# The routed experts' first projection made with the weights stationary, so that its tile comes out turned

## The diff under test

The first projection takes the weights as the stationary operand and the turned rows as the moving one, so its output tile has the hidden units on the partitions, as the second projection wants it. `turn_hidden` and its two PSUM banks are gone. The stationary weights of a tile's expert are first copied by VectorE from the resident array `wup` into `wnow` (two buffers by two halves), one tile ahead. The bias is now one value per partition and group of 128 hidden units, broadcast along the slots, and is loaded in that layout. GELU reads the biased sum in SBUF and writes one of two sets of buffers.

```diff
--- before.py
+++ after.py
@@ -1208,7 +1208,7 @@
             sb = lambda name, shape, dt=F32: weights.enter_context(nc.sbuf_tensor(name, shape, dt))
             e["wup"], e["wdn"] = sb("wup", [P, DC, E, F]), sb("wdn", [P, E, FC, D])
-            e["bup"], e["bdn"] = sb("bup", [P, E, F]), sb("bdn", [P, E, D])
+            e["bup"], e["bdn"] = sb("bup", [P, E, FC]), sb("bdn", [P, E, D])
             e["expert_of"] = sb("expert_of", [P, COLS], I32)
             e["row_of"] = sb("row_of", [P, COLS], I32)
             e["dest_of"] = sb("dest_of", [P, COLS], U32)
@@ -1334,7 +1334,8 @@
                         if q:
                             copy_turned(q - 1, expert[q - 1])
                     copy_turned(RING - 1, expert[RING - 1])
-                act.dma_start(a["bup"][:, :, :].rearrange("p e f -> p (e f)"), a["b_up"].rearrange("e f -> (e f)").partition_broadcast(P)).then_inc(a["w_loaded"], 16)
+                act.dma_start(a["bup"][:, :, :].rearrange("p e f -> p (e f)"), a["b_up"].rearrange("e (f p) -> p (e f)", p=P),
+                              allow_slow_non_contiguous=True).then_inc(a["w_loaded"], 16)
                 act.dma_start(a["bdn"][:, :, :].rearrange("p e f -> p (e f)"), a["b_down"].rearrange("e f -> (e f)").partition_broadcast(P)).then_inc(a["w_loaded"], 16)
                 act.wait_ge(lg_ready, 1)
@@ -1542,14 +1543,15 @@
         ident, expert_of, row_of, dest_of, wup, wdn, bup, bdn = (a[n] for n in ("ident", "expert_of", "row_of", "dest_of", "wup", "wdn", "bup", "bdn"))
         HALF = F // 2
         rows = [sb(f"x_rows{k}", [P, D]) for k in range(2)]; rows_t = sb("x_rows_t", [P, DC, P])
-        pre = [sb(f"x_pre{h}", [P, HALF]) for h in range(2)]
-        act_t = [sb(f"x_act{h}", [P, HALF]) for h in range(2)]
+        wnow = [[sb(f"x_wnow{k}{h}", [P, DC, HALF]) for h in range(2)] for k in range(2)]
+        pre = [sb(f"x_pre{h}", [P, FC // 2, P]) for h in range(2)]
+        act_t = [[sb(f"x_act{k}{h}", [P, FC // 2, P]) for h in range(2)] for k in range(2)]
         y = [sb(f"x_y{k}", [P, D]) for k in range(2)]
         row_now = [sb(f"x_row_now{k}", [P, 1], I32) for k in range(2)]; dest_now = [sb(f"x_dest_now{k}", [P, 1], U32) for k in range(2)]
         rt_ps, y_ps = ps("x_rt_ps"), ps("x_y_ps")
-        up_ps = [ps(f"x_up_ps{h}") for h in range(2)]; at_ps = [ps(f"x_at_ps{h}") for h in range(2)]
-        turned, rows_ready, up_ready, pre_ready, act_turned, act_ready, y_ready, y_done = (
-            sem(n) for n in ("turned", "rows_ready", "up_ready", "pre_ready", "act_turned", "act_ready", "y_ready", "y_done"))
+        up_ps = [ps(f"x_up_ps{h}") for h in range(2)]
+        turned, rows_ready, w_ready, up_ready, pre_ready, act_ready, y_ready, y_done = (
+            sem(n) for n in ("turned", "rows_ready", "w_ready", "up_ready", "pre_ready", "act_ready", "y_ready", "y_done"))
         loaded, y_stored = ([sem(f"{n}{k}") for k in range(2)] for n in ("loaded", "y_stored"))
         y_free, pool_step, pool_passed = sem("y_free"), sem("pool_step"), sem("pool_passed")
@@ -1564,6 +1566,7 @@
                 sp.sem_inc(pre_ready, 2)
                 sp.sem_inc(act_ready, 2)
                 sp.sem_inc(y_done, 1)
+                sp.sem_inc(y_ready, 2)
                 sp.sem_inc(y_free, 2)
                 sp.wait_ge(a["w_loaded"], 16 * (3 * E + 2))
@@ -1617,48 +1620,39 @@
                         last = pe.transpose(rt_ps[:, c * P:(c + 1) * P], rows[k][:, c * P:(c + 1) * P], ident[:, :])
                     last.then_inc(turned, 1)
-                def up(n, x):
+                def up(n, k):
                     pe.wait_ge(rows_ready, n + 2)
                     for h in range(2):
+                        pe.wait_ge(w_ready, n * 2 + h + 1)
                         pe.wait_ge(pre_ready, n * 2 + h + 1)
-                        for c in range(DC):
-                            last = pe.matmul(up_ps[h][:, :], rows_t[:, c, :], wup[:, c, bass.ds(x, 1), h * HALF:(h + 1) * HALF].rearrange("p e f -> p (e f)"),
-                                             start=c == 0, stop=c == DC - 1)
+                        for g in range(FC // 2):
+                            for c in range(DC):
+                                last = pe.matmul(up_ps[h][:, g * P:(g + 1) * P], wnow[k][h][:, c, g * P:(g + 1) * P],
+                                                 rows_t[:, c, :], start=c == 0, stop=c == DC - 1)
                         last.then_inc(up_ready, 1)
-                def turn_hidden(n):
-                    for h in range(2):
-
-                        pe.wait_ge(pre_ready, n * 2 + h + 3)
-                        pe.wait_ge(act_ready, n * 2 + h + 1)
-                        for f in range(FC // 2):
-                            last = pe.transpose(at_ps[h][:, f * P:(f + 1) * P], pre[h][:, f * P:(f + 1) * P], ident[:, :])
-                        last.then_inc(act_turned, 1)
-
-                def down(n, x):
+                def down(n, k, x):
                     pe.wait_ge(y_done, n + 1)
                     pe.wait_ge(act_ready, n * 2 + 4)
                     for f in range(FC):
                         h, g = divmod(f, FC // 2)
-                        last = pe.matmul(y_ps[:, 0:D], act_t[h][:, g * P:(g + 1) * P], wdn[:, bass.ds(x, 1), f, :].rearrange("p e n -> p (e n)"),
+                        last = pe.matmul(y_ps[:, 0:D], act_t[k][h][:, g, :], wdn[:, bass.ds(x, 1), f, :].rearrange("p e n -> p (e n)"),
                                          start=f == 0, stop=f == FC - 1)
                     last.then_inc(y_ready, 1)
                 turn(0, 0, 0)
-                up(0, expert(0))
+                up(0, 0)
                 turn(1, 1, 0)
-                turn_hidden(0)
                 with pe.Fori(0, LAST // 2) as it:
                     for k in range(2):
                         n = it * 2 + k + 1
-                        x_last, x = expert(n - 1), expert(n)
-                        up(n, x)
+                        x_last = expert(n - 1)
+                        up(n, 1 - k)
                         turn(n + 1, k, it + 1)
-                        down(n - 1, x_last)
-                        turn_hidden(n)
-                down(LAST, expert(LAST))
+                        down(n - 1, k, x_last)
+                down(LAST, LAST % 2, expert(LAST))
             @block.scalar
             def _(act):
@@ -1666,19 +1660,21 @@
                     act.wait_ge(turned, n + 3)
                     act.activation(rows_t[:, :, :].rearrange("p c t -> p (c t)"), rt_ps[:, 0:DC * P], ACT.Copy).then_inc(rows_ready, 1)
-                def gelu(n):
+                def gelu(n, k):
+
+                    act.wait_ge(y_ready, n + 1)
                     for h in range(2):
-                        act.wait_ge(act_turned, n * 2 + h + 1)
-                        act.activation(act_t[h][:, :], at_ps[h][:, :], ACT.Gelu_apprx_tanh).then_inc(act_ready, 1)
+                        act.wait_ge(pre_ready, n * 2 + h + 3)
+                        act.activation(act_t[k][h][:, :, :], pre[h][:, :, :], ACT.Gelu_apprx_tanh).then_inc(act_ready, 1)
                 copy_rows(0)
                 copy_rows(1)
-                gelu(0)
+                gelu(0, 0)
                 with act.Fori(0, LAST // 2) as it:
                     for k in range(2):
                         n = it * 2 + k + 1
                         copy_rows(n + 1)
-                        gelu(n)
+                        gelu(n, 1 - k)
             @block.vector
             def _(dve):
@@ -1686,24 +1682,40 @@
                     at = slice(n, n + 1) if isinstance(n, int) else bass.ds(n, 1)
                     return dve.value_load(expert_of[0:1, at], min_val=0, max_val=E - 1)
-                def add_up(n, x):
+                def stage_up(n, k, h, x):
+
+                    if not isinstance(n, int):
+                        dve.wait_ge(up_ready, n * 2 + h - 3)
+                    dve.tensor_copy(wnow[k][h][:, :, :], wup[:, :, bass.ds(x, 1), h * HALF:(h + 1) * HALF].rearrange("p c e f -> p c (e f)")).then_inc(w_ready, 1)
+
+                def add_up(n, h, x):
+                    dve.wait_ge(up_ready, n * 2 + h + 1)
+                    dve.wait_ge(act_ready, n * 2 + h + 1)
+                    dve.tensor_tensor(pre[h][:, :, :], up_ps[h][:, :].rearrange("p (f t) -> p f t", f=FC // 2),
+                                      bup[:, bass.ds(x, 1), h * FC // 2:(h + 1) * FC // 2].rearrange("p e f -> p (e f)").unsqueeze(2).broadcast_to([P, FC // 2, P]),
+                                      ALU.add).then_inc(pre_ready, 1)
+
+                def add_down(n, k, x):
+
+                    dve.wait_ge(y_free, n + 1)
+                    dve.wait_ge(y_ready, n + 3)
+                    dve.tensor_tensor(y[k][:, :], y_ps[:, 0:D], bdn[:, bass.ds(x, 1), :].rearrange("p e n -> p (e n)"), ALU.add).then_inc(y_done, 1)
+
+                for n in range(2):
+                    x = expert(n)
                     for h in range(2):
```

(22 more changed lines are left out.)

## The program it belongs to

```python
h = layernorm(x + o, g1, b1)
probs = jax.nn.softmax(h @ wg, axis=-1)
topv, topi = jax.lax.top_k(probs, K)                      # K = 2, E = 8
topv = topv / topv.sum(-1, keepdims=True)
w = (topv[..., None] * jax.nn.one_hot(topi, E, dtype=h.dtype)).sum(-2)
h1 = jax.nn.gelu(jnp.einsum('bsd,edf->ebsf', h, w1) + bb1[:, None, None, :])   # D 256 -> F 1024
y = jnp.einsum('ebsf,efd->ebsd', h1, w2) + bb2[:, None, None, :]               # F 1024 -> D 256
moe = jnp.einsum('ebsd,bse->bsd', y, w)
return layernorm(h + moe, g2, b2)
```

## Where the time went without the edit

| what | value |
|---|---|
| median of 3 executions | 2789.86 us (2786.05 to 2789.97) |
| the profiled execution's own time, and its span | 2787.81 us, 2786.1 us |
| mean granted TensorE clock (share of full) | 0.918 |
| TensorE busy in the span | 2379.2 us, 85% |
| VectorE, ScalarE, GpSimd busy | 58%, 49%, 33% |
| 2400 to 2640 us (within the expert loop): TensorE busy, granted clock | 240.00 of 240.00 us, 1.00 |
| the same stretch: weight loads, VectorE, ScalarE, GpSimd busy | 166.98, 54.54, 44.05, 70.94 us |
| pace of the loop: first to last pass of the first projection | 2093.5 to 2656.1 us, 71 tiles |

### Its profile

The page is one execution under the profiler, slowest core; times in us unless marked ns, Lnnn a source line. Parts: engine busy times, 40 slices in busy tenths (PEclk is TensorE's granted clock), DMA queues, the critical chain, the costliest instruction groups (busy, mean ns, idle before and its releaser), DMA issues. The chain is left out here.

```text
span 2786.1 us, 50106 instructions
## 1 busy us (share of the span) xinstructions
PE 2379.2 (85%) x16356; PEld 1522.5 (55%) x16357; DVE 1626.6 (58%) x4420; ACT 1375.7 (49%) x2430; POOL 906.8 (33%) x1769
## 2 busy tenths in 40 slices
PE   3888899999999999999999999985459999999920
PEld 1445555455555565666666666652456666766710
DVE  4768796676776676676766766764562222222248
ACT  3879764453443467777777777773201111111111
POOL 5455422122222232322322376662002323222221
PEclk7989999999999999999999999996559999999965
DMA  7878533152233345555455365561730011101134
GB/s 230 212 205 209 142 89 91 35 118 55 67 87 98 89 106 122 122 122 122 117 127 122 73 160 119 126 132 57 268 129 30 30 33 32 33 32 32 32 138 171
DMA packets 206180, 300.51 MB, mean 108 GB/s; under 512 B 24918, under 2 KB 144512, under 8 KB 199585
## 3 DMA queue, kind: packets, MB, share of 16 engines
q1 hardware_dynamic: 183808, 253.78, 35.9%
q10 hardware_dynamic: 15264, 26.22, 2.7%
q0 software_dynamic: 6912, 17.97, 2.1%
HBM read 205.57 MB, written 93.22 MB: 107 GB/s over the span
## 5 line engine op out<-in xcount | busy, mean ns | idle before, releaser
L1112 DVE TENSOR_REDUCE mx<-s_ps 128x2 f32<-128x512 f32 (+1 forms) x1024 | 657.3, 683 | 216.0 <-PE s_ps L870 141.3
L995 ACT ACTIVATE ex<-t_ps 128x512 f32<-128x512 f32 (+1 forms) x1280 | 684.2, 577 | 193.8 <-PE t_ps L901 149.3
L901 PE MATMUL t_ps<-qs,ks 123*128 123x256 bf16 x2048 | 362.0, 278 | 9.9 <-ACT ex L995 5.8
L926 PE MATMUL pv_ps<-ex,va 128*32 128x256 f32 (+1 forms) x5120 | 325.7, 381 | 2.3 <-POOL ex L1035 2.3
L989 ACT ACTIVATE qs<-tr_ps 27x2048 bf16<-27x2048 bf16 x128 | 239.2, 1869 | 144.7 <-PE tr_ps L883 142.0
L847 PE MATMUL pre_ps<-wexp,xt 128*128 128x512 f32 x512 | 265.6, 628 | 6.7 <-DVE moe L1176 2.6
L1626 PE MATMUL x_up_ps<-wup,x_rows_t 128*128 x568 | 257.8, 597 | 1.9 <-issue 1.3
L1645 PE MATMUL x_y_ps<-wdn,x_act 128*128 x1136 | 257.0, 379 | 0.9 <-ACT x_act L1672 0.9
L901 PEld LDWEIGHTS t_ps<-qs,ks 123*128 123x128 bf16 x2048 | 175.0, 99 | 142.2 <-ACT ex L995 64.7
L1692 DVE TENSOR_TENSOR x_pre<-x_up_ps,bup 128x512 f32<-128x512 f32 x142 | 98.2, 691 | 233.0 <-PE x_up_ps L1626 233.0
L1645 PEld LDWEIGHTS x_y_ps<-wdn,x_act 128*128 128x128 f32 x1136 | 210.3, 190 | 26.8 <-issue 1.2
(11 more groups left out here) (255 smaller groups left out, 3783.2 us busy)
## 6 DMA issues: line engine op xcount, KB each, us to landing
q_parts<-pq SPq DMA_DIRECT2D x128, 192.0 KB
qs<-q_parts SPq DMA_DIRECT2D x64, 384.0 KB, 5.0
qs<-q_parts SPq DMA_DIRECT2D x192, 128.0 KB, 5.9
k_parts<-pk SPq DMA_DIRECT2D x96, 192.0 KB
ks<-k_parts SPq DMA_DIRECT2D x96, 192.0 KB
ks<-k_parts SPq DMA_DIRECT2D x288, 64.0 KB
ks<-ctx_k_parts SPq DMA_DIRECT2D x64, 192.0 KB
ks<-ctx_k_parts SPq DMA_DIRECT2D x192, 64.0 KB
```

The source lines that it names most:

```text
L901: last = pe.matmul(dst[:, t * T:(t + 1) * T], key[0:ROWS, h, t * P:(t + 1) * P], qs[q_at][0:ROWS, h, :], start=True, stop=True)
L926: last = pe.matmul(pv_ps[i * VW:(i + 1) * VW, q0:T], val[:, t, k * QH + i, :], e, start=r == 0 and t == 0, stop=r == srcs - 1 and t == NT - 1,
L995: act.activation(ex[:, n % EXPS, 0:w], t_ps[n % 2][:, 0:w], ACT.Exp).then_inc(t_read, 1)
L1112: dve.tensor_reduce(dst, s_ps[n % S_BANKS][:, :].rearrange("p (a b) -> p a b", a=dst.shape[-1]), AX.X, ALU.max).then_inc(s_read, 1)
```

## Measured

The edit saved 1.7% of the run time.

The changed kernel takes 2736.99 us as the median of four executions (2731.57 to 2740.34); the kernel before, run beside it, takes 2787.95 us (2782.48 to 2789.97). The ratio is 0.9831, with a 95% interval of 0.9811 to 0.9852: 1.7% faster.

A forecast was written before the change was run, and what follows sets the result against it. TensorE, never waiting in the routed-expert loop, was taken as the bound. From 2,790 us, minus 53 (a tile gains 0.82 to 0.34 us, 58 to 24 us over 71 tiles), plus 5 for the bias: 2,742 us, range 2,722 to 2,776.

The forecast's parts named there:

- What bounds the loop: Routed-expert loop: TensorE never waits, each group starts where the last one's work is through; pace about 7.99 us a tile.
- The turns: TensorE in the expert loop: the hidden tile's eight turns leave, minus 0.87 us a tile, on the path.
- The short passes: First projection, 32 passes of 128 columns for 8 of 512: 3.49 us at 0.109 a pass (likelier), 3.97 at 0.124.
- The sum: Whole kernel: 2,790 minus 53 plus 5 gives 2,742 us, range 2,722 to 2,776; faster 0.90, within 0.2% 0.03.
- The weight copies: VectorE, off the path: two copies a tile at 1.2 us each, a tile ahead, beside 1.53 us of work; half idle.
- GpSimd's slack: GpSimd in the expert loop: it keeps about its slack after the change; no size given.
- The bias: Load before the loop, 8,192 pieces of 4 bytes: about 60 us hide it; 5 us counted for delay, including ScalarE's exponential.
- way to the other side: Bias load: pieces take over 120 us, loop begins 65 us later, time near 2,800 us; slower overall was given 0.07.

## Looking back

### Why the prediction was right

The cause of the gain: in the expert loop TensorE is nearly always busy (399.3 of the 400 us between 2110 and 2510 us in the changed kernel), and each of the 71 tiles lost eight 128x128 float32 transposes of the hidden tile, 0.87 us, against 0.13 us more for the first projection. The pace went from 7.98 to 7.25 us a tile, and the stretch from the first to the last pass of the first projection from 562.6 to 510.8 us. Putting eight transposes back in the changed kernel, with no engine waiting for them, brought the pace to 8.12 us and the kernel from 2737 to 2797 us, so it is the passes themselves and not the waits around them.

**What bounds the loop.** The prediction said TensorE, since each of its groups starts where the one before has run through. Held: in the changed kernel TensorE is busy for all 200 us between 2200 and 2400 us at a granted clock of 1.00.

**The turns.** The prediction took 0.87 us a tile off for the eight transposes, from their starts in the trace before. Held to the digit: put back, they cost 0.87 us a tile again.

**The short passes.** The first projection went from 8 passes of 512 columns a tile to 32 of 128. The prediction took 0.109 us a short pass as likelier, from the transposes, and 0.124 us as the other bound, from the gate projection's short passes. Measured is 0.112 us, a projection of 3.57 us against 3.44. With the rows stationary again (8 passes of 512 columns, no transposes) the pace was 7.11 us and the loop 9.2 us shorter, so this term is 9 us, where the prediction's bounds meant 4 to 38 us. Its reason held too: the weight load sets such a pass. With 64 in place of 128 moved columns a pass still took 0.110 us, and with 64 moved columns and 64 weight columns 0.060 us. A quarter of a long pass is 3.44 / 32 = 0.1075 us, so 128 moved columns take nearly as long as the load beside them. The Trainium skill, TensorE: Matmul & The Clock Gate, section LDWEIGHTS (loading the stationary operand), gives a load's time in ns as its number of columns over 1.2. An estimate from that is 107 ns for 128 columns and 53 ns for 64; the runs lie close above, at 110 and 60 ns.

**The sum.** A gain of 0.73 us a tile over 71 tiles is 52 us, where 53 us were forecast; the loop shows 51.8 us. That close a match is partly luck: the prediction's likelier pass price gives 58 us and its other bound 24 us, and the 53 us between them were not worked out. The time came out 5 us below the point forecast of 2742 us, inside its range of 2722 to 2776 us; 3.9 us of the gain between the two profiles lie ahead of the routing's last gate projection, where nothing was changed.

**The weight copies.** The prediction put them beside TensorE, at 1.2 us each, with VectorE left half idle. They are beside it: with the copies cut to two elements the pace stayed 7.25 us. Both sizes were off. VectorE's work before was 45.50 us in 200, 1.8 us a tile and not the 1.53 us that the prediction counted. A copy of 1,024 elements takes 0.69 us, while a two-operand instruction on as many takes 1.22 us:

```profile
L1522 DVE TENSOR_TENSOR r_ht<-r_row_at,r_lane_f 128x1024 f32<-128x1024 f32 x8 | 9.8, 1224 | 3.8 <-PE r_g_ps L1394 3.8
```

So VectorE is busy for 79.74 of 200 us in the changed kernel, and 60% idle. The Trainium skill, VectorE: DVE Perf Modes, section The perf-mode tier table (the rule you actually need), puts a float32 copy within SBUF at twice the base rate and a two-tensor operation at the base rate, and the trace agrees: 688 against 1,224 ns.

**GpSimd's slack.** This step failed. The prediction said that GpSimd keeps about its slack. GpSimd waits twice a tile, and only one of the waits is slack. The wait ahead of the gather is as long in both kernels (1.93 us before, 1.92 us after, on the mean of the tiles between 2120 and 2520 us), and it is the landing of the scatter ahead of it: in program order GpSimd waits for that landing first, and the next gather's column copy comes 2.7 to 3.3 us after the scatter's start in both. The profile of the kernel before names TensorE's turn of the rows as the releaser, which came at nearly the same time; with the transposes put back, at a pace of 8.12 us, the wait was 1.93 us as well and the scatter's landing was named. The slack is the wait ahead of the scatter, for VectorE's result. It fell from 1.94 to 1.04 us a tile: 0.73 us of that is the shorter pace, and 0.12 us the scatter's longer instruction. GpSimd's rows of the timeline in the kernel before:

```profile
2303.10 1.00 POOL L1589 DMA_INDIRECT expert_rows<-x_y,x_dest_now  x1 [0.92 <-POOL x_dest_now L1587]
2305.93 0.18 POOL L1579 COPY x_row_now<-row_of 128x1 int32 x1 [1.82 <-PE x_rt_ps L1617]
2309.99 0.18 POOL L1587 COPY x_dest_now<-dest_of 128x1 uint32 x1 [2.07 <-DVE x_y L1699]
```

GpSimd's rows of the timeline in the changed kernel:

```profile
2300.61 0.19 POOL L1582 COPY x_row_now<-row_of 128x1 int32 x1 [1.82 <-DMA expert_rows<-x_y,x_dest_now]
2301.62 1.00 POOL L1584 DMA_INDIRECT x_rows<-h_normed,x_row_now  x1 [0.82 <-POOL x_row_now L1582]
2303.70 0.18 POOL L1590 COPY x_dest_now<-dest_of 128x1 uint32 x1 [1.08 <-DVE x_y L1702]
2304.81 1.00 POOL L1592 DMA_INDIRECT expert_rows<-x_y,x_dest_now  x1 [0.92 <-POOL x_dest_now L1590]
2307.88 0.18 POOL L1582 COPY x_row_now<-row_of 128x1 int32 x1 [2.08 <-DMA expert_rows<-x_y,x_dest_now]
```

7.27 us from gather to gather, less 1.08 us, is a chain of 6.2 us (before, 7.98 less 1.94, so 6.0 us). The lost slack cost nothing yet. But with the first projection shortened to 2.08 us, by 64 moved columns and 64 weight columns a pass, TensorE began to wait for gathered rows and the pace stopped at 6.4 us.

**The bias.** The prediction allowed 5 us for 8,192 pieces of 4 bytes, either for a late landing or for a held-up exponential. It is the second, and 3.3 us: the transfer landed in 11.2 us, long before the loop, but the issue of the next one kept ScalarE for 9.12 us, and the routing's exponential started 3.3 us late. The transfer's size and time to landing, and ScalarE's queue over the whole kernel (packets, MB):

```profile
bup<-in_L_ffn_bb ACTq DMA_DIRECT2D x1, 32.0 KB, 11.2
...
q10 hardware_dynamic: 23328, 22.06, 2.6%
```

Read in one piece, the same 32 KB left the next issue at 0.84 us and gave the 3.3 us back. The prediction's way to the other side, in which the pieces take over 120 us and the kernel ends near 2,800 us, did not come. The Trainium skill, DMA: Bandwidth & Descriptors, section Rules for kernel authors, warns that a strided last dimension lowers to one descriptor per element; the trace agrees, with 23,328 packets on ScalarE's queue in place of 15,264, which is 8,192 more less the 128 of the old load.

### What to carry to other kernels

When TensorE is full, making a product come out already turned is worth the passes of the turn, less what shorter passes cost; compare the starts of its groups, since busy times overlap. In these runs no pass was shorter than its weight load: 128 moved columns sat right at that limit (0.112 us), so swapping the operands cost only 9 us, and moving 64 columns saved no more than 0.05 us a tile. Before shortening one engine's step, work out the next engine's chain per step, and keep a transfer of many tiny pieces off the queue of an engine that has something urgent to do next.

### What the runs showed of the hardware that was not expected

- A load of 128 float32 weight columns runs beside the pass before it, even beside one of 64 columns. At the long passes' 0.84 ns a column (0.430 us for 512) 64 columns take 0.054 us, and 128 take 0.1075 us, yet both passes follow each other at 0.110 to 0.112 us: that is the load alone, not load plus columns, although each load is drawn 0.19 us long in the trace.
- Weight copies on VectorE lengthen GpSimd's scatter instruction beside them: 1,124 ns on the mean, 1,004 ns with the copies cut to two elements, and 1,002 ns in the kernel before. The Trainium skill, SBUF — State Buffer, section SBUF: two separate sides, says that a float32 copy within SBUF keeps GpSimd from a pair of ports that the two share, so that it cannot write a transfer's descriptors meanwhile; the trace agrees, by 120 ns a scatter. At the start of the loop, beside four copies in a row, the first gather took 1.77 us in place of 1.22 us; no run takes those four copies away, so the cause of this one is not shown.
- An issue of a transfer can hold ScalarE for 9.12 us when the transfer ahead of it has 8,192 pieces, though it moves only 32 KB; with the same bytes in one run of 256 a partition the issue took 0.84 us.
